# Routing moved into the attention bodies, block loads three ahead, score products on row halves: a transformer block on one core

## The diff under test

The routing of batch i - 2 is cut into pieces that stand between the steps of layer 0's body i; only the last batch (and half the scatters of the one before) is routed after layer 0. The normalisation of routed rows moves from VectorE to GpSimd. All bodies of layers 0 and 1 are written out, without a hardware loop. A block's rows have three buffers instead of two and are loaded three ahead; the block's first weights are loaded from GpSimd's queue instead of SyncE's. The gathers of layer 1 have two buffers and stand at eight steps of a body instead of one; the additions of gathered rows stand between the maxima. The outer phase's score products read 48 (first) and 50 (second) rows of one half of the partitions, with the second product of head n ^ 1 next to the first of head n; the causal layers keep the zero-padded stacks of 112 and 128 rows, which are cleared at the end of the outer phase. The inner bodies of the gate pieces hold the same operations as before.

```diff
+        XSLOT = 3
+        blk_x = [q_parts[:, n, :].bitcast(F32) for n in range(XSLOT)]
...
+        fetched = [w1_sb[:, 2 * n:2 * n + 2, :].rearrange("p n (c d) -> p (n c) d", c=TC) for n in range(2)]
+        route_xn = [w1_sb[:, 4 + n, :].rearrange("p (c d) -> p c d", c=TC) for n in range(2)]
...
             n = ph.first_batch
+            if ph is not outer:
+                for b in range(NB + 1):
+                    body(n + b, b % 2, b > 0, b < NB, b < NB - 1)
+                return
...
+        def routed_at(ph, i, ago):
+            return ph is layer[0] and i >= ago
+        def second_head(ph, n):
+            return n ^ 1 if ph is outer else n
...
             def stack_q(ph, b, q):
-                stack(ph, b, Qs[q], q_dram, ph.s["q_spilled"], ph.s["q_stacked"])
+                stack(ph, b, [Qs[q][0]] * 2 if ph is outer else Qs[q], q_dram, ph.s["q_spilled"], ph.s["q_stacked"])
...
             def fill_block(j):
-                e = sp.value_load(blk_expert[0:1, j:j + 1], min_val=0, max_val=E - 1)
-                wait(sp, tok["hidden"], (j - WSLOT + 1) * FC)
-                sp.dma_start(blk_w1[j % WSLOT], e_w1[0, bass.ds(e, 1), :, :].rearrange("o d f -> (o d) f"))\
-                    .then_inc(w1_loaded[j % WSLOT], 16)
-                r = sp.value_load(blk_row[0:1, j:j + 1], min_val=0, max_val=ROWS - BLK)
+                r = row_of[j] = sp.value_load(blk_row[0:1, j:j + 1], min_val=0, max_val=ROWS - BLK)
...
-                wait(sp, tok["blk_T"], j - 1)
+                wait(sp, tok["blk_T"], j - XSLOT + 1)
...
-            fill_block(0)
-            fill_block(1)
+            for j in range(XSLOT):
+                fill_block(j)
             for j in range(NBLK):
-                if j + 2 < NBLK:
-                    fill_block(j + 2)
+                if j + XSLOT < NBLK:
+                    fill_block(j + XSLOT)
                 store_block(j)
...
+            def route_normalise(b, piece):
+                t = route_xn[b % 2]
+                if piece == 0:
...
+                    pool.tensor_tensor(t, tokens(yr, b), mean_var2[:, :, 0:1].to_broadcast([P, TC, P]), ALU.subtract)\
+                        .then_inc(tok["rstd_chain"], 1)
+                else:
+                    pool.wait_ge(tok["rstd_chain"], b * 3 + 3)
+                    pool.tensor_tensor(t, t, rstd2[:, :].unsqueeze(2).to_broadcast([P, TC, P]), ALU.mult)\
+                        .then_inc(tok["xn_ready"], 1)
...
+            FETCH_STEPS = (0, 1, 2, 9, 10, 11, 14, 15)
+            SCATTER_STEPS = (12, 13, 14, 15)
+            SCATTER_STEPS_NEXT = (0, 2, 10, 11)
...
+                def clear_queries(n):
+                    pool.wait_ge(s["scores_k"], (NB - 1 + n) * UNITS)
+                    pool.memset(Qs[n][0][:], 0.0).then_inc(s_const, 1)
...
-                            if k == 9 and ph is layer[1] and cur and not (isinstance(i, int) and i >= 2 * NB - 3):
-                                fetch(i + (3 - NB))
+                            if ph is layer[1] and k in FETCH_STEPS and cur and not (isinstance(i, int) and i >= 2 * NB - 3):
+                                fetch(i + (3 - NB), 1 - q, FETCH_STEPS.index(k))
+                            if routed_at(ph, i, 2):
+                                if k < 2:
+                                    route_normalise(i - 2, k)
+                                if k == 9:
+                                    route_before(i - 2)
+                                    route_gap(i - 2)
+                                if k in SCATTER_STEPS:
+                                    route_scatter(i - 2, SCATTER_STEPS.index(k))
+                            if routed_at(ph, i, 3) and k in SCATTER_STEPS_NEXT:
+                                route_scatter(i - 3, SCATTER_STEPS_NEXT.index(k) + 4)
...
+            for n in range(4, 2 * TC):
+                route_scatter(NB - 2, n)
+            route_before(NB - 1)
+            route_gap(NB - 1)
+            for n in range(2 * TC):
+                route_scatter(NB - 1, n)
+
+            pool.wait_ge(tok["table_ready"], 2)
+            for j in range(NBLK):
+                e = pool.value_load(blk_expert[0:1, j:j + 1], min_val=0, max_val=E - 1)
+                wait(pool, tok["hidden"], (j - WSLOT + 1) * FC)
+                pool.dma_start(blk_w1[j % WSLOT], e_w1[0, bass.ds(e, 1), :, :].rearrange("o d f -> (o d) f"))\
+                    .then_inc(w1_loaded[j % WSLOT], 16)
...
+                                if (k, n) in GATE_PIECES and routed_at(ph, i, 2):
+                                    route_gate(i - 2, GATE_PIECES[k, n])
+                                if ph is layer[1] and cur and k in (1, 2) and not (isinstance(i, int) and i >= 2 * NB - 2):
+                                    finish_tokens(i + (2 - NB), q, k - 1, n)
...
                     wait(pe, s["max_done"], i * UNITS + max(0, v + 1 - first_banks(ph)))
-                    pe.matmul(bank_q(ph, v)[:, 0:w], Qs[q][h % 2][0:SHIFT_ROW, h // 2, c * P:(c + 1) * P],
-                              Ks[q][0:SHIFT_ROW, h // 2, 0:w], start=True, stop=True).then_inc(s["scores_q"], 1)
+                    if ph is outer:
+                        rows_, queries = slice(64 * (h % 2), 64 * (h % 2) + KROWS), Qs[q][0]
+                    else:
+                        rows_, queries = slice(0, SHIFT_ROW), Qs[q][h % 2]
+                    pe.matmul(bank_q(ph, v)[:, 0:w], queries[rows_, h // 2, c * P:(c + 1) * P],
+                              Ks[q][rows_, h // 2, 0:w], start=True, stop=True).then_inc(s["scores_q"], 1)
...
                     g, c = step // TC, step % TC
-                    u, h = step * HG + n, g * HG + n
+                    u, h = step * HG + n, g * HG + second_head(ph, n)
...
+                            if routed_at(ph, i, 2):
+                                if k == 5:
+                                    take("A")
+                                    route_T(i - 2)
+                                    freed["A"] = (tok["hT_ready"], R0 + i - 1)
+                                if k == 7:
+                                    take("B")
+                                    route_logits(i - 2)
+                                    freed["B"] = (tok["logits_copied"], i - 1)
+                                if k == 9:
+                                    take("A")
+                                    route_rank(i - 2)
+                                    freed["A"] = (tok["gate_chain"], (i - 2) * GATE_STEPS + 5)
```

More of the change, by code:

```diff
@@ L210, in adaln_block @@
         place_f = sb("place_f", [P, TC, 2])
-        place_now = sb("place_now", [P, TC * 2], I32)
+        place_now = [sb(f"place_now{n}", [P, TC * 2], I32) for n in range(2)]
         row0, row1 = av_sb[0][0:1, :], av_sb[1][0:1, :]
@@ L333, in adaln_block @@
         Q0 = 2 * NB
-        seq_loaded = w1_loaded + x_loaded[0:1]
-        seq_loaded_from = [(NBLK + 2 - n) // 3 * 16 for n in range(3)] + [(NBLK + 1) // 2 * 16]
+        seq_loaded = x_loaded + y_rows_out[0:1]
+        seq_loaded_from = [(NBLK + XSLOT - 1 - n) // XSLOT * 16 for n in range(XSLOT)] + [(NBLK + 1) // 2 * 16]
         SLOT_DMAS = 4
@@ L491, in ready @@
                         handed_over(sp, ph, b, ("scores_k", (NB - 1) * UNITS))
+                        if ph is layer[0] and isinstance(b, int) and b < 2:
+                            sp.wait_ge(s_const, 3 + b)
                         stack_q(ph, b, q)
@@ L663, in fill_region, with fetch @@
                                x_in.rearrange("b (p r) d -> (b p) (r d)", r=NB * S // P)).then_inc(x_rows_out[0], 16)
[L665 to L672, removed]
+            def fetch(b, par, m):
+                if m == 0:
+                    wait(pool, tok["place_now"], b + 1)
+                    wait(pool, tok["finished"], b - 1)
+                pool.indirect_dma_start(out=fetched[par][:, m, :], out_offset=None, in_=routed[:, :],
+                                        in_offset=bass.IndirectOffsetOnAxis(ap=place_now[par][:, m:m + 1], axis=0))\
+                    .then_inc(rows_fetched[par], 16)
@@ new lines, in route_before @@
+            def route_before(b):
+                pool.wait_ge(tok["chosen"], b + 1)
+                wait(pool, tok["rank_ready"], b)
+                n = b * (TC + 1)
+                pool.tensor_copy(before[:, 0, :], before[:, TC, :]).then_inc(tok["before_chain"], 1)
+                for c in range(TC):
+                    pool.wait_ge(tok["before_chain"], n + c + 1)
+                    pool.tensor_tensor(before[:, c + 1, :], before[:, c, :], chosen[:, c, :], ALU.add)\
+                        .then_inc(tok["before_chain"], 1)
@@ L770, in body @@
                                 after_next(("xn", k - 12), i, q, cur)
+                            if routed_at(ph, i, 1) and k == 15:
+                                route_rstd(i - 1)
+                        if ph is outer and isinstance(i, int) and i >= NB - 1:
+                            clear_queries(i + 1 - NB)
```

(155 more changed lines are left out.)

191 lines of the change are left out of this document (61 added, 130 removed).

## What the kernel has to compute

```python
h = layernorm(x) * (1 + ca) + sa
x = x + ga * outer_attention(h)            # softmax(t @ xh^T / sqrt(8)) @ V, 16 heads
h = layernorm(x) * (1 + cb) + sb
y = h
for l in (0, 1):
    y = y + causal_attention(ln(y))         # 16 heads of 8
    g = ln(y)
    if l == 0:                              # per token: logits = g @ gate, top 2, softmax of the two
        cw = combine_weights(g @ gate_w[0] + gate_b[0])          # [8, 512, 8]
    else:                                   # per sequence
        cw = combine_weights(mean_over_tokens(g) @ gate_w[1] + gate_b[1])
    y = y + sum_e(cw[e] * (gelu(g @ w1[l, e] + b1) @ w2[l, e] + b2))
out = x + gb * y
```

## Baseline

| what | us |
|---|---|
| median of 3 runs | 2126.47 (2125.37 to 2133.65) |
| the profiled execution | 2135.64, span 2134.0 |
| TensorE busy (matmuls) | 1604.9 (75%) |
| VectorE busy | 1174.9 (55%) |
| ScalarE busy | 958.4 (45%) |
| GpSimd busy | 685.9 (32%) |

### Profiler output for the unedited kernel

The page is one execution under the profiler, slowest core; times in us unless marked ns, Lnnn a source line. Parts: engine busy times, 40 slices in busy tenths (PEclk is TensorE's granted clock), DMA queues, the critical chain, the costliest instruction groups (busy, mean ns, idle before and its releaser), DMA issues.

```text
span 2134.0 us, 37286 instructions
## 1 busy us (share of the span) xinstructions
PE 1604.9 (75%) x9686; PEld 854.5 (40%) x9799; DVE 1174.9 (55%) x4024; ACT 958.4 (45%) x2082; POOL 685.9 (32%) x823
## 2 busy tenths in 40 slices
PE   4999899998798999942246666664178888998597
PEld 1233333333344444421135555554024434444375
DVE  3888788885687888823310000000077778985333
ACT  1466666667366666620022222221035555666332
POOL 5122222231444554235520000001545555442122
PEclk9899999999799999965566666676579999999798
DMA  4633333333222234000011111111333333220231
GB/s 111 169 81 80 88 87 87 93 100 85 60 62 62 61 76 91 17 20 27 26 58 52 56 51 50 50 54 44 78 70 71 71 71 70 61 61 2 57 108 53
DMA packets 95003, 142.53 MB, mean 67 GB/s; under 512 B 15351, under 2 KB 79054, under 8 KB 89934
## 3 DMA queue, kind: packets, MB, share of 16 engines
q1 hardware_dynamic: 89662, 112.27, 22.6%
q0 software_dynamic: 5152, 28.19, 3.9%
HBM read 90.44 MB, written 66.85 MB: 74 GB/s over the span
## 4 chain that ended last, share of the span: by engine, by line
PE 28%; issue 8%; POOL 7%; DMA 5%; DVE 4%; SPq 3%; ACT 1%; DVEq 0%; another core or an unknown queue 0%; ACTq 0%; POOLq 0%
PE bank L1788 7%; DMA work<-routed_rows_dram 4%; PE bank L1650 3%; PE bank L1635 3%; PE bank L1624 3%; POOL routed_rows_dram L843 3%; PE bank L1729 3%; PE bank L1736 3%; POOL w_sb L670 2%; PE bank L1803 1%; PE bank L1779 1%; PE bank L1591 1%; PE bank L1540 1%; SPq L543 1%; SPq L541 1%
## 5 line engine op out<-in xcount | busy, mean ns | idle before, releaser
L940 ACT ACTIVATE work<-bank 128x512 f32<-128x512 f32 (+3 forms) x1536 | 677.1, 492 | 458.8 <-PE bank L1635 368.9
L1624 PE MATMUL bank<-stacks 112*128 112x512 bf16 (+3 forms) x1536 | 506.0, 343 | 99.4 <-DVE row_max L1217 40.5
L1217 DVE CUSTOM_DVE_ANT_0 bank<-bank,mask_q 128x512 f32<-128x512 f32 (+3 forms) x1024 | 480.6, 510 | 117.4 <-PE bank L1624 72.2
L1635 PE MATMUL bank<-stacks 128*128 128x512 bf16 (+3 forms) x1423 | 455.8, 334 | 21.8 <-ACT work L940 12.9
L1220 DVE TENSOR_REDUCE row_max<-bank 128x1 f32<-128x512 f32 x512 | 326.5, 682 | 76.2 <-PE bank L1624 73.8
L1650 PE MATMUL bank<-work,Vt 128*32 128x512 f32 (+3 forms) x3072 | 333.2, 506 | 32.8 <-POOL work L727 26.3
L1635 PEld LDWEIGHTS bank<-stacks 128*128 128x128 bf16 x1536 | 154.0, 102 | 405.4 <-ACT work L940 306.5
L727 POOL TENSOR_SCALAR_AFFINE_SELECT work<-work 128x512 f32<-128x512 f32 x256 | 163.5, 640 | 394.5 <-ACT work L940 394.0
L1624 PEld LDWEIGHTS bank<-stacks 112*128 112x128 bf16 x1536 | 152.9, 100 | 185.2 <-DVE row_max L1217 71.2
L1429 DVE TENSOR_TENSOR work<-bank,qk_f 128x256 f32<-128x256 f32 x39 | 16.6, 425 | 377.9 <-PE bank L1788 377.9
L670 POOL DMA_INDIRECT w_sb<-routed_rows_dram,place_now x64 | 61.3, 958 | 418.2 <-DMA routed_rows_dram<-work 390.5
(11 more groups left out here) (225 smaller groups left out, 1748.2 us busy)
## 6 DMA issues: line engine op xcount, KB each, us to landing
stacks<-q_parts_dram SPq DMA_DIRECT2D x48, 384.0 KB, 5.5
stacks<-k_parts_dram SPq DMA_DIRECT2D x48, 384.0 KB, 5.8
work<-in_L_ffn_e_w_dram SPq DMA_DIRECT2D x39, 256.0 KB, 2.7
q_parts_dram<-q_parts SPq DMA_DIRECT2D x48, 192.0 KB, 2.7
w_sb<-in_L_ffn_e_w_dram SPq DMA_DIRECT2D x32, 256.0 KB, 3.0
q_parts_dram<-q_parts SPq DMA_DIRECT2D x48, 128.0 KB, 2.6
stacks<-shift SPq DMA_DIRECT2D x384, 2.0 KB
k_parts_dram<-k_parts SPq DMA_DIRECT2D x32, 192.0 KB
```

Source lines behind the costliest of these rows:

```text
L940: act.activation(probs(ph, step)[:, n, :], bank_k(ph, u)[:, 0:w], ACT.Exp, scale=SCALE).then_inc(s["exp_done"], 1)
L1217: dve.tensor_tensor_reduce(bank_q(ph, v)[:, 0:w], bank_q(ph, v)[:, 0:w], mask_q[:, S - w:S], 1.0, NEG, ALU.add, ALU.max, row_max[:, at:at ...
L1624: pe.matmul(bank_q(ph, v)[:, 0:w], Qs[q][h % 2][0:SHIFT_ROW, h // 2, c * P:(c + 1) * P], Ks[q][0:SHIFT_ROW, h // 2, 0:w], start=True, stop ...
L1635: pe.matmul(bank_k(ph, u)[:, 0:S - lo], Ks[q][:, h // 2, c * P:(c + 1) * P], Qs[q][h % 2][:, h // 2, lo:S], start=True, stop=True).then_in ...
```

## Expected

It took TensorE and VectorE together to bound the attention phases, and latency the routing and blocks between layers. Terms: 2126 - 120 + 30 - 175 - 20 - 30 = about 1811; predicted 1820 us, range 1735 to 1905.

## Timing with the edit

New time over old: 0.823, so faster.

The kernel takes 1751.7 us (median of four runs, 1744.3 to 1759.2) against 2126.2 us: ratio 0.823, 95% interval 0.819 to 0.828, 374 us less. The profiled execution has a span of 1757.7 us.

What follows compares the result with a forecast made beforehand.

Steps and rivals of the forecast that it cites:

- Blocks: Expert blocks between layer 0 and layer 1: loads three ahead remove the row wait and the clock rises, -175 us.
- The wait: Expert blocks: loads three ahead remove 3.63 us of idle time from a block of about 9.6 us, -140 over 39.
- The clock: Expert blocks: without the pause the clock rises above 0.68 for some of the remaining 6 us, another -35.
- Routing: Stretch after layer 0: seven of eight batches' routing leave its 165 us, about 45 us remain, -120.
- Layer 0: Layer 0 takes in the routing work, about 6 us of VectorE a body; 4 us added to each of eight, +30.
- The case against the forecast: Layer 0 bodies grow 20 us (+160) behind GpSimd, weight loads come too late for blocks: 2166 us; slower given 0.02.
- Layer 1 with the gathers ahead of it: Layer 1: spread gathers and late masks move TensorE from 84% busy toward layer 0's 93%, -20.
- Outer phase: Outer phase: score products on different row halves run together, over half of VectorE's 46.7 us wait goes, -30; otherwise nothing.

## Looking back

### Why the prediction was near, and which step was too small

The main cause of the gain is the order of loads in the expert blocks. Before, a block's rows were loaded behind the store of an earlier block and a weight load, so that TensorE waited 3.2 us on average for a block's rows, and its granted clock was 0.68. With rows loaded three ahead, and weights on another engine's queue, TensorE does not wait for rows, its clock is 1.00, and from the first to the last result a block takes 3.83 us on average instead of 9.84: 38 of them went from 374.0 to 145.7 us. With the old block loop put back alone in the changed kernel it took 1956.8 instead of 1751.7 us: 205 of the 374 us.

The prediction, 1820 us in a range of 1735 to 1905, held the 1751.7 us, but its sum of 1811 us was 59 us too high, mostly in one term:

- Blocks, forecast -175 us, measured -228. The mechanism was read rightly: the transposes wait for their rows, and without the wait the clock rises. Both sizes were off, in opposite directions. The wait was put at 140 us, 3.63 us in each of 39 blocks; but 3.63 us was the wait of one block, and from 1100 to 1450 us of the kernel before, TensorE waited 3.2 us on average, in 34 waits:

```profile
PE bank L1779 <- DMA work<-routed_rows_dram: 109.6, 34, 4.2
```

  The clock was put at "another" 35 us and was worth three times that. Between the first and the last result TensorE ran 976 products in both kernels; it was busy with them for 250.1 us before, at a granted clock of 0.68, and for 142.0 us after, at 1.00. So 108 of the 228 us came with the clock, and 120 us were idle time that went (123.9 us before, 3.7 us after). The durations stood in the trace of the kernel before at both levels, 1.2 and 2.4 GHz. These are the second products of two of its blocks, the first at a granted clock of 1.00 and the second at 0.50:

```profile
1097.98 1.95 PE L1788 MATMUL bank<-w_sb,work 128*128 x16
1300.39 3.77 PE L1788 MATMUL bank<-w_sb,work 128*128 x16 [0.22 <-issue]
```

  Filling the wait with idle products in the kernel before brought the clock to 1.00 and a block to 8.14 us. So the clock alone gave 1.7 us of a block while the loads kept their order; wait and clock had to go together.
- Routing, forecast -120, measured -128. One batch, twelve scatters (its eight and four of the batch before) of about 1.26 us apiece from start to start and the block table remained, and took 41.8 us between the last residual of layer 0 and the first block's result.
- Layer 0 grew by 28.3 us, forecast +30. A body of about 49 us became 3.5 us longer. VectorE's share of the time there stayed at 86% (258.2 of 300 us before, 259.2 after), so by an estimate from these shares it got about 3 us of work more in a body, where the forecast had put 6. The case against the forecast, bodies longer by 20 us because GpSimd holds the masks up, and weight loads from GpSimd's queue too late for the blocks, did not come: GpSimd was busy 199 of 300 us in layer 0, with its scatters spread among the masks, and in the blocks TensorE was busy 97% of the time.
- Layer 1 with the gathers ahead of it, forecast -20, measured -36. With the eight gathers in one place again layer 1 took 21.7 us more and TensorE waited 24.8 us in all, up to 5.4 us at a time, for masks. The step had the mechanism and took its size from busy shares; the waits of layer 1 in the trace of the kernel before would have given it nearer, 26.0 us for masks in six pieces:

```profile
PE bank L1650 <- POOL work L727: 26.0, 6, 5.8
```

  Of the 36 us, 22 are shown to come from the place of the gathers; the rest is open.
- Outer phase, forecast -30, measured -28 up to its last maxima. With padded rows the last maxima came 27.9 us later. Of this the profiled execution gave back 14 us in the phase's drain, the stretch from the last maxima to the last residual addition, which took 46.4 us at a clock of 0.52; four other kernels with the same products ran it in 34 to 36 us at 0.86 to 0.87, against 32 us with padded rows. So most of the slow drain is a matter of that execution, and its cause is open. Neighbouring products on two halves do run together. Timeline of TensorE in the changed kernel:

```profile
302.35 0.39 PE L1741 MATMUL bank<-stacks 50*128 50x512 bf16 x1
302.36 0.60 PE L1726 MATMUL bank<-stacks 48*128 48x512 bf16 x2
302.58 0.38 PE L1741 MATMUL bank<-stacks 50*128 50x512 bf16 x1
```

The same in the kernel before:

```profile
301.63 0.38 PE L1635 MATMUL bank<-stacks 128*128 128x512 bf16 x1
301.85 0.38 PE L1624 MATMUL bank<-stacks 112*128 112x512 bf16 x1
302.07 0.38 PE L1635 MATMUL bank<-stacks 128*128 128x512 bf16 x1
302.29 0.38 PE L1624 MATMUL bank<-stacks 112*128 112x512 bf16 x1
```

Four padded products start 0.22 us apart; four on halves start in two pairs, 0.01 us apart within a pair. The Trainium skill, page "TensorE: Matmul & The Clock Gate", section "Why this matters for your kernels", says of products on few rows that those in distinct row groups run at the same time and that a single one on 32 rows takes as long as one on 128. The trace agrees, with 48 rows in place of 32: starts 10 ns apart, and 386 ns with 48 rows against 383 ns with 112. VectorE is now busy 325 of the 370 us from 100 to 470 us, 279 of them with maxima of 680 ns each, which leaves little more to gain there.

Between the two causes in the block loop: with two row buffers and the weights on GpSimd's queue a block took 6.63 us, with three buffers and the weights on SyncE's queue 4.31, with both as before 9.49, with both changed 3.83. So the third buffer carries the gain, and the weight issues count where they stand between a store and the row load that is waited for. What is still open is why the loop with SyncE's weights is 0.5 us a block slower. In 140 us of its blocks TensorE waits 13.7 us, of which 5.6 are for rows and 5.3 for ScalarE's activations, against 3.6 us in 130 us of the changed kernel; no run separates the causes.

### What to carry to other kernels

Look in a loop for a load that stands behind a store in one engine's program: if the store waits for the end of the block, the load's issue and landing lie on the path, although there are two buffers; here one buffer more took them off. When such a wait goes, take its mean over the stretch and not one block's, and price the rest of the block at the clock that a dense stretch of the same kernel shows, from rows at the full level, and not at the mean clock of the stalled loop. A queue of short instructions on a helper engine costs time where another engine waits for the instruction behind it (here 4.3 us for each 10 us of gathers), so spread it over the steps.

### What was not expected of the hardware

A wait of about 2.1 us in each block of 6.63 us left the granted clock at 0.99 (TensorE busy 140 of 225 us), where waits of about 3.1 us in blocks of 9.49 us went with a clock of 0.74 (218 of 335 us busy). In the drain of the outer phase one execution ran at 0.52 with TensorE busy 37.4 of 46.4 us, while four others with the same products there had 0.86 to 0.87; nothing in these traces says why.
